# Two cells of the second weight tile move ahead of a cell of the first, in a kernel that quantises weights and multiplies

## What was changed

In the list of cells (1, 0) and (1, 1) stand ahead of (0, 2). TensorE does tile 1's turns right behind cell (0, 1), no longer between parts of cell (0, 2), and does (0, 2) behind (1, 1). VectorE turns activation tile 9 after the third pick pair of tile 1 instead of the first, and tiles 10 and 11 behind tile 1's sum instead of within its picks; tiles 12 to 15 follow in another grouping, and the evictions follow the new order of the cells. ScalarE's and GpSimd's lists are put in the matching order.

```diff
-    CELLS = [(0, 0), (0, 1), (0, 2), (1, 0), (1, 1), (1, 2), (0, 3), (1, 3)]
+    CELLS = [(0, 0), (0, 1), (1, 0), (1, 1), (0, 2), (1, 2), (0, 3), (1, 3)]
...
             tokens_part(1)
             cell_half(0, 0, 1)
             cell_half(0, 1, 1)
-            cell_part(0, 2, range(0, 6))
             turn_weight(1, 0)
-            cell_part(0, 2, range(6, 7))
             subtract_wh(1, 0)
-            cell_part(0, 2, range(7, 8))
             turn_weight(1, 1)
             cell_part(1, 0, range(0, 2))
             subtract_wh(1, 1)
             cell_part(1, 0, range(2, 4))
             cell_half(1, 0, 1)
-            for j, c in ((1, 1), (1, 2), (0, 3)):
+            for j, c in ((1, 1), (0, 2), (1, 2), (0, 3)):
                 for h in range(2):
                     cell_half(j, c, h)
...
             w_low(0, 1)
             for k in range(1, TH):
                 mask(1, k)
-                if k < 4:
-                    x_hi(8 + k)
+                if k == 4:
+                    x_hi(9)
             w_hi(1, 0)
             w_low(1, 0)
-            x_hi(12)
+            x_hi(10)
             w_hi(1, 1)
-            x_hi(13)
+            x_hi(11)
             w_low(1, 1)
-            x_hi(14)
-            x_hi(15)
+            for n in range(12, NX):
+                x_hi(n)
...
             for k in range(TH):
                 for h in range(2):
                     pick(1, k, h)
-                if k < 3:
-                    x_turn(9 + k)
+                if k == 2:
+                    x_turn(9)
                 if k == 3:
                     evacuate(0, 0)
             for h in range(2):
                 finish(1, h)
+            for n in range(10, 12):
+                x_turn(n)
             evacuate(0, 1)
-            for n in range(12, 15):
+            for n in range(12, 14):
                 x_turn(n)
             for h in range(2):
                 add_low_rank(2, h)
-            x_turn(15)
-            evacuate(0, 2)
+            for n in range(14, NX):
+                x_turn(n)
+            evacuate(1, 0)
             for k in range(TH):
                 for h in range(2):
                     pick(2, k, h)
                 if k in (0, 4):
-                    evacuate(1, 0 if k == 0 else 1)
+                    evacuate(*((1, 1) if k == 0 else (0, 2)))
...
             for n in range(5):
                 x_lo(n)
             normalise(1)
-            for n in range(5, 13):
+            for n in range(5, 12):
                 x_lo(n)
             normalise(2)
             begin(2)
-            for n in range(13, NX):
+            for n in range(12, NX):
                 x_lo(n)
```

## The program it belongs to

```python
lora_delta = lora_B @ lora_A * (LORA_ALPHA / LORA_RANK)
cb = codebook / jnp.clip(jnp.max(jnp.abs(codebook)), 1e-08)
scale = jnp.exp(scale_log)
wg = (weight + lora_delta).reshape(O, I // GROUP, GROUP)
normalized = wg / scale
thresholds = (cb[:-1] + cb[1:]) * 0.5
idx = jnp.searchsorted(thresholds, normalized, side='left')
quantized = cb[idx]
w = jax.lax.stop_gradient(quantized - normalized) + normalized
w_q = (w * scale).reshape(O, I)
w_eff = w_q + lora_delta
return x + x @ w_eff.T
```

## The kernel as it stood

| | |
|---|---|
| time, median of 3 runs | 227.01 us (226.18 to 227.55) |
| the profiled execution, its own time | 227.09 us |
| its span in the profile | 225.3 us |
| TensorE (PE) busy | 202.4 us, 90% of the span |
| VectorE (DVE) busy | 147.6 us, 66% |
| ScalarE (ACT) busy | 99.5 us, 44% |
| GpSimd (POOL) busy | 75.6 us, 34% |
| chain that ended last, by engine | PE 82%, DVE 7%, issue 3% |

### One profiled run, no edit

How to read it: one execution, slowest core, us unless ns; L and a number is a source line. 1 busy time by engine, 2 the same in 40 slices (tenths; PEclk the granted TensorE clock), 3 DMA queues, 4 the chain that set the end, 5 groups by cost and what they waited for, 6 DMA issues and landing times.

```text
span 225.3 us, 2617 instructions
## 1 busy us (share of the span) xinstructions
PE 202.4 (90%) x882; PEld 162.2 (72%) x882; DVE 147.6 (66%) x245; ACT 99.5 (44%) x107; POOL 75.6 (34%) x44
## 2 busy tenths in 40 slices
PE   0870388999999999999999999999999999999993
PEld 0510254887888888888888888888888888888893
DVE  0799999989569666999999939999911111111120
ACT  3749798872987016858636157638100100000000
POOL 1069799950899343000510351410120220000000
PEclk9999999599999999999999999999999999999999
DMA  5999999973003652230301681552011791002445
GB/s 115 226 232 231 230 232 234 235 188 93 0 19 77 168 112 47 48 96 0 93 21 51 136 185 51 120 111 55 24 29 52 156 211 22 0 0 63 101 104 108
DMA packets 50173, 24.07 MB, mean 107 GB/s; under 512 B 38768, under 2 KB 49008, under 8 KB 50160
## 3 DMA queue, kind: packets, MB, share of 16 engines
q1 hardware_dynamic: 47840, 23.61, 47.5%
q10 hardware_dynamic: 2320, 0.30, 0.8%
HBM read 13.41 MB, written 8.39 MB: 97 GB/s over the span
## 4 chain that ended last, share of the span: by engine, by line
PE 82%; DVE 7%; issue 3%; DVEq 0%
PE acc L345 24%; PE acc L347 24%; PE acc L346 24%; DVE v L648 4%; DVE xt_whole L627 2%; PE acc L316 2%; PE acc L292 1%; PE acc L304 1%; PE acc L303 1%; PE acc L373 1%; PE acc L372 1%; PE acc L371 1%; DVE un L635 1%; DVE v L655 1%; PE acc L357 1%
## 5 line engine op out<-in xcount | busy, mean ns | idle before, releaser
L345 PE MATMUL acc<-xh,wh 128*128 128x512 f32 x244 | 96.8, 397 | 0.8 <-ACT wl L455 0.8
L347 PE MATMUL acc<-xh,wl 128*128 128x512 f32 x244 | 96.0, 393 | 0.0
L346 PE MATMUL acc<-xl,wh 128*128 128x512 f32 x244 | 95.9, 393 | 0.0
L648 DVE COPY_PREDICATED v<-masks,acc 128x512 f32<-128x512 int32 x112 | 74.0, 728 | 9.5 <-ACT masks L449 8.5
L449 ACT ACTIVATE masks<-un,nthr 128x1024 f32<-128x1024 f32 x49 | 55.9, 1151 | 27.0 <-DVE v L648 19.9
L689 DVE STREAM_TRANSPOSE osb<-acc 128x512 f32<-128x512 f32 x31 | 21.9, 707 | 50.5 <-PE acc L347 50.3
L345 PEld LDWEIGHTS acc<-xh,wh 128*128 128x128 f32 x244 | 46.6, 191 | 10.7 <-issue 1.2
L347 PEld LDWEIGHTS acc<-xh,wl 128*128 128x128 f32 x244 | 46.4, 190 | 9.9
L346 PEld LDWEIGHTS acc<-xl,wh 128*128 128x128 f32 x244 | 46.6, 191 | 9.5
L860 POOL TENSOR_TENSOR xl<-xt_whole,xh 128x1024 fp32r<-128x1024 f32 x16 | 38.0, 2394 | 10.4 <-ACT xh L432 10.3
L854 POOL TENSOR_TENSOR un<-un,rscale 128x1024 f32<-128x1024 f32 x7 | 13.3, 1900 | 35.5 <-DVE un L635 35.5
(11 more groups left out here) (76 smaller groups left out, 119.6 us busy)
## 6 DMA issues: line engine op xcount, KB each, us to landing
out_dram<-osb SPq DMA_DIRECT2D x60, 128.0 KB, 2.5
un<-in_L_cond_weight_dram SPq DMA_DIRECT2D x32, 128.0 KB, 3.2
xraw<-in_x_dram SPq DMA_DIRECT2D x24, 128.0 KB, 4.5
osb<-in_x_dram SPq DMA_DIRECT2D x24, 128.0 KB, 6.4
xh_landing<-in_x_dram SPq DMA_DIRECT2D x16, 128.0 KB, 7.6
xraw<-xraw SPq DMA_DIRECT2D x64, 32.0 KB, 1.8
a_whole<-in_L_cond_lora_A_dram SPq DMA_DIRECT2D x2, 256.0 KB, 4.1
v<-in_L_cond_lora_B_dram SPq DMA_DIRECT2D x4, 64.0 KB, 2.9
```

Source lines behind the costliest of these rows:

```text
L345: nc.tensor.matmul(acc[:, n % 2, :], wh[:, j % 2, k, :], xh[:, k, toks], start=k == 0, stop=False)
L346: nc.tensor.matmul(acc[:, n % 2, :], wh[:, j % 2, k, :], xl[:, k, toks], start=False, stop=False)
L347: last = nc.tensor.matmul(acc[:, n % 2, :], wl[:, j % 2, k, :], xh[:, k, toks], start=False, stop=k == KT - 1)
L648: nc.vector.copy_predicated(v_half(j, h), m.bitcast(I32), codes[:, k + 1, j, :, h].unsqueeze(2).unsqueeze(3) .to_broadcast([P, NA, KH, Q]) ...
```

## Forecast, written ahead of the run

TensorE was taken to bound the kernel from 36.15 us on, so gaps in its stream lengthen it. A loss of 3.9 us for the wait and 1.5 to 2.5 us for the clock led to 232.7 us, range 230.0 to 235.0.

## Timing with the edit

Run time went up by 2.1%.

The changed kernel takes 231.37 us (231.12 to 231.62, 4 runs) beside 227.07 us (226.18 to 227.55, 4 runs) for the kernel before: ratio 1.0206, 95% interval 1.0168 to 1.0244. It is slower by 4.3 us.

A forecast was written before the change was run, and what follows sets the result against it.

The forecast's parts named there:

- Taking the filler away opens a gap on TensorE: TensorE behind cell (0, 1), without cell (0, 2): asks for tile 1's first sum at about 49.4 us, waits about 2.6 us.
- a bare chain of about 3.0 from the sum to cell (1, 0): Turn 0.65, ScalarE's copy 0.59, subtraction about 0.47, copy 0.59, turn 0.65 us, no longer hidden under cell (0, 2).
- The sum of tile 1 can't move before 51.95 us: VectorE: eviction of cell (0, 0) can't move before 46.86 us, three pick pairs follow; saved turns become idle time.
- The clock falls in the gap, for 3 to 5 us, and costs 1.5 to 2.5 us: TensorE's gap of 2.6 us, with two short ones behind it, probably brings half clock again.
- The early fall costs the kernel before about 3 us, and sparing it could make the change faster: Rival: shifted work spares the clock's fall at 39 to 45 us; time about 225.5 us; faster given 0.05.
- The later activation tiles keep slack: Cell (0, 2) begins after 66 us in the changed kernel; tiles 10 and 11 should be ready near 60.
- 3.9 for the wait: From 49.38 us to cell (1, 0) near 55.0: 5.6 us, against 1.7 before beyond cell (0, 2)'s matmuls; 3.9 us lost.
- the weight turn at 36.15 us: Taken as TensorE's first weight turn, from which on TensorE hardly idles and bounds the kernel until the end.

## Review

### Why the prediction was right in direction and range, and what it had wrong

**The main cause.** In the kernel before, cell (0, 2), 24 matmuls of weight tile 0, ran on TensorE while VectorE finished the sum of weight tile 1, without which TensorE can't turn that tile. The change puts cell (1, 0) there, which needs that sum. TensorE waits for it, 3.56 us in the profile, and then for two copies of ScalarE that used to be hidden, 0.77 us each; in these waits its clock falls to half. With the order of the cells changed alone, and every activation tile left where it stood, the whole loss is there: 231.88 us. With unread matmuls in the waits of the changed kernel, the mean clock stayed at 0.997 to 1.000 and the kernel took 228.16 us instead of 230.39 on the same chip: 2.2 us of the loss are the clock. The rest, 228.16 against 226.63 us of the kernel before, is the wait itself, less a wait that the change removes: where no clock falls in either kernel, the stretch of the table below takes 44.6 us instead of 41.8.

One stretch holds the whole loss: from the end of tile 0's second sum, up to which all lists are the same, to the first low-rank matmul of tile 3. Behind it all seven profiles take 146.6 to 146.7 us more.

| kernel | stretch, us (start to end) |
|---|---|
| before, first profile, clock falls at 38.6 us | 42.5 (36.09 to 78.63) |
| before, second profile, clock 1.00 | 41.8 (36.00 to 77.81) |
| changed, first profile | 47.7 (34.96 to 82.70) |
| changed, second profile | 47.2 (35.27 to 82.45) |
| changed, waits filled | 44.6 and 44.6 (35.70 to 80.27, 35.89 to 80.50) |
| order of the cells alone | 48.4 (34.71 to 83.14) |

The stretch grew by 5.2 to 5.4 us and the spans by 4.0 (225.3 to 229.3) and 4.7 (224.4 to 229.1): the difference is the earlier start of the stretch. In all seven profiles it starts 29.2 to 29.3 us behind the landing of the scale's load (5.69 and 5.99 us in the changed kernel, 6.86 and 6.71 before, 6.40 and 6.64 with the waits filled). Why the load lands sooner in some was not tried; the lists up to there are the same. So filling the waits saves 2.6 and 3.1 us within the stretch, of which the later landing hides a part in the whole time.

**Taking the filler away opens a gap on TensorE: right.** The forecast was a wait of 2.6 us and a bare chain of about 3.0 from the sum to cell (1, 0). Measured were 3.56 us, and 3.1 us from the turn's start at full clock, 4.3 with the clock down. The wait was larger because TensorE came to it sooner, at 45.1 us by the profile where the forecast had 49.4, and the sum less so, at 48.8 where it had 51.95.

**The sum of tile 1 can't move before 51.95 us: wrong.** The forecast had the turns taken out of the picks end as idle time, because the eviction of cell (0, 0) in the middle of VectorE's list would still wait for TensorE until 46.86. In the changed kernel that eviction ran at 43.72 without waiting, and the sum was ready near 48.8. From the end of tile 0's sum it took 13.9 us; before, 15.9 in the first profile and 15.4 in the second, where the eviction did not wait for TensorE either. The error was to take a time set by one execution's slow clock (TensorE at half pace until 45 us) as fixed. With the turns left within the picks, and only the cells moved, that time was 15.4 us, the wait 5.11 us and the kernel took 231.88 us. So the move of the turns is worth 1.5 us of the wait, and 0.5 to 1.5 us of the time, depending on which measurement of the changed kernel it is set against (231.37 or 230.39). A part of the two turns, 2.4 us together, did become idle time, for another reason: VectorE waits 1.50 us for ScalarE's masks in the picks of the changed kernel, and 0.7 in all in the second profile of the kernel before.

**The clock falls in the gap, for 3 to 5 us, and costs 1.5 to 2.5 us: right, but for its length.** The granted clock went to 0.50, the level of 1.2 GHz, in both profiles of the changed kernel: at 47.3 us, within the wait for the sum, in the first, and at 50.4, within the wait for ScalarE's first copy, in the second. It stayed there for 10.2 and 6.8 us; matmuls started every 0.43 us instead of 0.23 until about 57 us, and the cost was 2.2 us of the time. The Trainium skill, page "TensorE: Matmul & The Clock Gate", section "What's actually happening", gives 1.2 GHz as the state of an idle array; the traces agree, with 0.50 in or behind waits of 3.56 and 3.55 us.

**The early fall costs the kernel before about 3 us, and sparing it could make the change faster: half right, and the size was wrong.** The early fall, which stood at 38.6 us in the first profile of the kernel before, was indeed absent in both profiles of the changed kernel. But it was absent in the second profile of the kernel before as well, so the change need not be what spared it. And there TensorE, at full pace, ran into a wait of 2.12 us for the low part of activation tile 11, which the slow clock had hidden: span 224.4 instead of 225.3 us, a gain of 0.9 and not 3. The new order does remove this wait, since cell (0, 2) comes later; that is its real gain, and it is smaller than the wait that it opens.

**The later activation tiles keep slack: right.** The low parts of tiles 10 and 11 were ready at 58.0 us, and cell (0, 2), which needs them, began at 66.4, without a wait.

**The sum.** The forecast of 232.7 us added 3.9 for the wait and about 1.8 for the clock, 5.7 in all; the measured loss was 4.3. Two errors stand against each other: tile 1's sum came 2.0 us sooner after tile 0's than forecast, and the clock stood at half for 10.2 and 6.8 us instead of 3 to 5. In the first profiles they leave a growth of 5.2 us in the stretch; what brings the loss in the time below that is the earlier landing of the scale's load, which was not forecast. So the direction came from the mechanism, and that the number came within 1.4 us was in part luck. The forecast also called the weight turn at 36.15 us the first; it is that of tile 0's second half, the first starts at 24.66, and no term hangs on it.

### What to carry to other kernels

A cell of matmuls that stands between a slow producer and its user is a cover: before it is moved, see when the producer ends, not only whether the cell's own inputs are late. A wait on TensorE can be priced twice, by its length and by the half pace behind it (here waits of 3.56 and 5.11 us were, one of 2.12 us was not); unread matmuls in the wait tell the two apart. An absence of waits in one profile may be the work of a slow clock in that execution: take a second profile of the kernel before, and look for the wait that a faster engine would meet. A start time read from one profile is a bound only if what set it is the same in the next.

### What the runs showed of the hardware that was not expected

TensorE's clock does not fall and rise at the same point in each execution of the same kernel. In the first profile of the kernel before it stood at 0.50 from 38.6 to 45.5 us; ahead of that TensorE had been idle for 0.9 us at once, and then ran a turn, low-rank matmuls and a subtraction. In the second, with 0.5 us of idle time in that place, it didn't fall there, nor in a wait of 2.12 us at 46.3. At the start of the first cell, six matmuls came at the half pace of 0.43 us in the one profile and ten in the other. The Trainium skill, page "TensorE: Matmul & The Clock Gate", section "What's actually happening", says that the number of slow matmuls at the start varies between runs of one kernel; these two profiles agree.

The granted clock of a window is not always the pace: at 30 to 31.5 us the changed kernel's profile shows 1.00, while its matmuls started every 0.43 us. So a mean granted clock leaves such a start out.

```profile
30.00:31.50 1.50, 1.50 (x5) 1.11 (x5) 1.50 (x2) 1.19 (x3) 1.50 (x2) 1.00 1.13 231
```
